# A four-layer graph network: segment sums with one product per tile, and attention scores spread by two wide products per tile

## The diff under test

In a sum pass the gathered rows land in a wider tile `both` of 128 + 17 (or 128 + 7) columns a row; ScalarE copies the edge's own columns beside them, one copy per group, and one product per tile takes both. In the attention pass the two halves of the scores and some powers of the edge's place in its window are packed into 16 columns per tile; one transpose per group turns four tiles of them, four ScalarE copies (one per head, with the rows of other heads scaled by 0) make a moving matrix of 64 x 512, and two products per tile with constant weights fill the bank: `pick_place` gives minus 2^100 times the squared distance between node and place, and `pick_score` adds the score. `cold`, its copy on ScalarE and the small products per head are gone. The constants are made at the start of the program. Cut to its core:

```diff
@@ constants
-    k.none4 = k.sb("none4", [P, H, P], BF16)
+    k.pick_score = k.sb("pick_score", [PKG, GT, P], BF16)
+    k.pick_place = k.sb("pick_place", [PKG, GT, P], BF16)
+    k.of_head = k.sb("of_head", [PKG, H])
...
-        e.tensor_scalar(k.none4[:, :, :], over(k.ident_b[:, :], H), NONE, None, ALU.mult).then_inc(s_cast, 1)
+        e.tensor_copy(node[:, :], node_i[:, :]).then_inc(s_cast, 1)
...
+        for t in range(GT):
+            at = t * diagonal
+            e.memset(flat[0][:, at:at + 2 * H], 1.0)
+            e.tensor_scalar(flat[1][:, at + 8:at + 9], node[:, :], 2 * FAR_OFF, None, ALU.mult)
+            e.memset(flat[1][:, at + 9:at + 11], -FAR_OFF)
+            e.tensor_scalar(flat[1][:, at + 11:at + 12], high[:, :], -FAR_OFF, None, ALU.mult)
+            e.tensor_scalar(flat[1][:, at + 12:at + 13], square[:, :], -FAR_OFF, None, ALU.mult)
+        for h in range(H):
+            e.memset(picks[:, 2, h, :, h:h + 1], 1.0)
+            e.memset(picks[:, 2, h, :, H + h:H + h + 1], 1.0)
...
+        e.tensor_copy(k.pick_score[:, :, :], turned[0][0:PKG, :, :])
+        e.tensor_copy(k.pick_place[:, :, :], turned[1][0:PKG, :, :])
+        e.tensor_copy(k.of_head[:, :], turned[2][0:PKG, :, 0])
...
+                m = e.transpose(turned[i][0:PKG, t, :], flat[i][:, t * PKG:(t + 1) * PKG], k.ident_b[:, :])
+            m.then_inc(s_turned, 1)
@@ attention_pass
-        cold = sb("cold", [P, 2, GT, P], BF16)
...
-        s_hi = sb("s_hi", [P, 2, GT * H], BF16)
-        s_lo = sb("s_lo", [P, 2, GT * H], BF16)
+        packed = sb("packed", [P, NREC, BT, PK], BF16)
+        square = sb("square", [P, 2, BT])
+        rows = sb("rows", [PKG, 2, H, P], BF16)
...
+        packed_t = k.psum[3][0:PKG, 320:320 + P // 2].bitcast(BF16)
...
+        def parts(g, lo, hi):
+            t = g % RG * GT
+            return packed[:, g // RG % NREC, t:t + GT, lo:hi]
...
+            e.memset(packed[:, :, :, 2 * H:], 1.0).then_inc(s_clear, 1)
...
         def scalar(e):
+            e.wait_ge(s_clear, 4)
             for g5, g3, g1 in steps((5, 3, 1)):
+                if g5 is not None and g5 % RG == 0:
+                    c = g5 // RG
+                    e.wait_ge(*st.loaded(g5))
+                    if c >= 2:
+                        e.wait_ge(s_place, 3 * (c - 1))
+                    place = st.recs[:, c % NREC, :, LOC]
+                    e.copy(packed[:, c % NREC, :, 8], place)
+                    e.activation(square[:, c % 2, :], place, ACT.Square).then_inc(s_place, 1)
+                    e.activation(packed[:, c % NREC, :, 9], place, ACT.Square).then_inc(s_place, 1)
...
-                if g3 is not None:
-                    e.wait_ge(s_hot, g3 + 1)
-                    if g3 >= 2:
-                        e.wait_ge(s_spread, 2 * (g3 - 1))
-                    e.activation(cold[:, g3 % 2, :, :], hot[:, g3 % 8, :, :], ACT.Copy, bias=1.0, scale=-1.0).then_inc(s_chill, 1)
...
                 if g5 is not None:
                     e.wait_ge(s_turn, g5 + 1)
+                    if g5 >= 2:
+                        e.wait_ge(s_pack_t, g5 - 1)
                     if g5 >= 4:
                         e.wait_ge(s_top_row, g5 - 3)
                     e.copy(hot_t[:, g5 % 4, :, :], turned).then_inc(s_flat, 1)
+                if g3 is not None:
+                    e.wait_ge(s_pack_t, g3 + 1)
+                    if g3 >= 2:
+                        e.wait_ge(s_spread, 2 * (g3 - 1))
+                    for h in range(H):
+                        i = e.activation(rows[:, g3 % 2, h, :], packed_t, ACT.Copy, scale=k.of_head[:, h:h + 1])
+                    i.then_inc(s_rows, 1)
 
         def tensor(e):
             e.wait_ge(s_keys, 16)
 
             def spreads(g, half):
-                b = g % 2
                 if half == 0:
-                    e.wait_ge(s_score, 4 * (g + 1))
-                    e.wait_ge(s_chill, g + 1)
+                    e.wait_ge(s_rows, g + 1)
                 if g >= 1:
                     e.wait_ge(s_reduce, 2 * (g - 1) + half + 1)
+                mine = rows[:, g % 2, :, :].rearrange("p h n -> p (h n)")
                 for t in (2 * half, 2 * half + 1):
-                    e.matmul(spread[:, t, :], cold[:, b, t, :], k.none4[:, :, :].rearrange("p h n -> p (h n)"),
-                             start=True, stop=False, skip_group_check=True)
-                    for h in range(H):
-                        c = t * H + h
-                        for s in (s_hi, s_lo):
-                            i = e.matmul(spread[:, t, h * P:(h + 1) * P], s[:, b, c:c + 1].to_broadcast([P, P]), k.ident_b[:, :],
-                                         start=False, stop=(h == H - 1 and s is s_lo), skip_group_check=True)
+                    e.matmul(spread[:, t, :], k.pick_place[:, t, :], mine, start=True, stop=False)
+                    i = e.matmul(spread[:, t, :], k.pick_score[:, t, :], mine, start=False, stop=True)
                 i.then_inc(s_spread, 1)
 
-            for g5, g4, g2, g1 in steps((5, 4, 2, 1)):
+            for g5, g4, g3, g2, g1 in steps((5, 4, 3, 2, 1)):
                 if g4 is not None:
                     at = windows_of(e, win, g4 * GT, GT)
                     e.wait_ge(s_flat, g4 + 1)
...
                 if g1 is not None:
                     e.wait_ge(s_top, (GT + 2) * g1 + GT + 1)
                     e.wait_ge(s_flat, min(g1 + 4, GROUPS))
+                    e.wait_ge(s_rows, min(g1 + 2, GROUPS))
                     if g1 >= 1:
                         e.wait_ge(s_below, g1)
                     for t in range(GT):
...
                         e.wait_ge(s_below, g5 - 3)
                     if g5 >= 1:
                         e.wait_ge(s_flat, g5)
+                    if g5 >= 3:
+                        e.wait_ge(s_rows, g5 - 2)
                     for t in range(GT):
                         i = e.transpose(turned[:, t, :], hot[:, g5 % 8, t, :], k.ident_b[:, :])
                     i.then_inc(s_turn, 1)
+                if g3 is not None:
+                    e.wait_ge(s_score, 4 * (g3 + 1))
+                    e.wait_ge(s_place, 3 * (g3 // RG + 1))
+                    if g3 >= 2:
+                        e.wait_ge(s_below, g3 - 1)
+                    if g3 >= 1:
+                        e.wait_ge(s_rows, g3)
+                    e.transpose(packed_t, parts(g3, 0, PK).rearrange("p t c -> p (t c)"), k.ident_b[:, :]).then_inc(s_pack_t, 1)
                 if g1 is not None:
                     e.wait_ge(s_mix, g1 + 1)
                     e.wait_ge(s_widen, g1 + 1)
...
 
...
             for g4, g3, g2, g1, g0 in steps((4, 3, 2, 1, 0)):
+                if g4 is not None and g4 % RG == 0:
+                    c = g4 // RG
+                    e.wait_ge(s_place, 3 * c + 2)
+                    e.tensor_tensor(packed[:, c % NREC, :, 10], square[:, c % 2, :], packed[:, c % NREC, :, 9], ALU.subtract).then_inc(s_place, 1)
...
                 if g3 is not None:
                     e.wait_ge(s_score, 4 * g3 + 2)
-                    if g3 >= 2:
-                        e.wait_ge(s_spread, 2 * (g3 - 1))
-                    e.tensor_copy(s_hi[:, g3 % 2, :], score[:, g3 % 4, :]).then_inc(s_score, 1)
+                    e.tensor_copy(parts(g3, 0, H), by_tile(score[:, g3 % 4, :])).then_inc(s_score, 1)
...
                 if g3 is not None:
                     e.wait_ge(s_score, 4 * g3 + 3)
-                    e.tensor_tensor(s_lo[:, g3 % 2, :], score[:, g3 % 4, :], s_hi[:, g3 % 2, :], ALU.subtract).then_inc(s_score, 1)
+                    e.tensor_tensor(parts(g3, H, 2 * H), by_tile(score[:, g3 % 4, :]), parts(g3, 0, H), ALU.subtract).then_inc(s_score, 1)
...
@@ sum_pass
     n_all = F + extra
     with ExitStack() as ctx:
         sb = scratch(k, ctx, f"sum_{side}")
-        st = Stream(k, side, sb("recs", [P, NREC, BT, COLS[side]]), sb("far", [P, RING, GT, F]))
+        both = sb("both", [P, RING, GT, n_all])
+        st = Stream(k, side, sb("recs", [P, NREC, BT, COLS[side]]), both[:, :, :, 0:F])
         hot = sb("hot", [P, RING, GT, P])
+        s_beside = k.sem(f"s_beside_{side}")
         win, p0 = k.win[side], k.passes * GROUPS
 
         def bank(g, t):
...
         def sync(e):
             for c in range(BLOCKS):
                 if c >= NREC:
-                    e.wait_ge(k.s_product, p0 + (c - NREC + 1) * RG)
+                    e.wait_ge(k.s_mark, p0 + (c - NREC + 1) * RG)
+                    e.wait_ge(s_beside, (c - NREC + 1) * RG)
+                    e.wait_ge(*st.gathered((c - NREC + 1) * RG - 1))
                 st.load(e, c)
 
         def gpsimd(e):
...
                 e.wait_ge(*st.gathered(g))
                 if g >= 4:
                     e.wait_ge(k.s_sum, GT * (p0 + g - 3))
+                e.wait_ge(s_beside, g + 1)
                 b = g % RING
                 for t in range(GT):
-                    e.matmul(bank(g, t)[:, 0:F], hot[:, b, t, :], st.far[:, b, t, :], start=True, stop=True)
```

(69 more changed lines are left out.)

## What the kernel has to compute

```python
# layer 0: attention over the edges that end in a node
a   = einsum('ehd,ehd->eh', q[src], k[dst]) / sqrt(32)     # 4 heads of 32
m   = segment_max(a, dst)                                  # per node and head
ex  = exp(a - m[dst]); sa = ex / segment_sum(ex, dst)[dst]
agg = segment_sum(v[src] * sa[:, :, None], dst)
# layer 1: relation-wise mean over both directions (not touched)
# layer 2: h = x[dst] + (edge_attr_16 @ W_edge + b_edge); agg = segment_sum(h, src)
# layer 3: msg = x[src] @ W + (edge_attr_6 @ We + be);    agg = segment_sum(msg, dst)
```

## Where the time went without the edit

| | us |
|---|---|
| time, median of 3 runs (lowest to highest) | 16602.53 (16602.01 to 16606.86) |
| the profiled execution: its own time | 16620.2 |
| the profiled execution: its span | 16618.5 |
| busy: PE, PEld | 10379.0, 8484.4 |
| busy: DVE, ACT, POOL | 8722.6, 2595.0, 11031.3 |
| attention pass: first to last gather start | 2252.5 to 6420.0 |
| sum pass of layer 2: first to last gather start | 11689.5 to 13776.8 |
| sum pass of layer 3: first to last gather start | 14293.7 to 16382.1 |

### Profiler output for the unedited kernel

One profiled execution on the slowest core, in us unless ns is written; L12 is line 12 of the kernel. 1 busy time (PEld: TensorE's weight loads), 2 busy tenths in 40 slices (PEclk: granted clock), 3 DMA queues, 4 the chain that ended last, 5 costly groups with the idle time before them and its releaser, 6 DMA issues. The chain is left out here.

```text
span 16618.5 us, 206200 instructions
## 1 busy us (share of the span) xinstructions
PE 10379.0 (62%) x60300; PEld 8484.4 (51%) x60300; DVE 8722.6 (52%) x26923; ACT 2595.0 (16%) x6666; POOL 11031.3 (66%) x11472
## 2 busy tenths in 40 slices
PE   7733357777777777555555455554677777777777
PEld 2200036666666665334444444443566664666666
DVE  8900037777777778775555555555333332333331
ACT  0011123333333332121111111111000001100000
POOL 4777777777777772027777777776677771477773
PEclk9955567888888887675555555555555555555555
DMA  2021122222222222232222322223222222222222
GB/s 77 10 55 52 51 64 63 63 63 63 63 64 63 64 62 58 93 108 58 57 57 57 55 62 62 61 62 54 63 62 61 62 62 48 74 57 58 58 57 40
DMA packets 689254, 1005.85 MB, mean 61 GB/s; under 512 B 233758, under 2 KB 487660, under 8 KB 688172
## 3 DMA queue, kind: packets, MB, share of 16 engines
q0 software_dynamic: 392896, 680.65, 17.6%
q1 hardware_dynamic: 295276, 312.01, 6.2%
HBM read 812.97 MB, written 178.86 MB: 60 GB/s over the span
## 5 line engine op out<-in xcount | busy, mean ns | idle before, releaser
L633 POOL DMA_INDIRECT far_rel_dst<-table_xw,recs_rel_dst x1664 | 1595.8, 959 | 1413.5 <-DMA recs_rel_dst<-rec_dst 906.4
L1479 DVE TENSOR_TENSOR acc<-banks,acc 128x145 f32 (+1 forms) x3328 | 1011.5, 304 | 2719.9 <-PE banks L1463 2357.5
L633 POOL DMA_INDIRECT far_sum_dst<-table_h,recs_sum_dst x1664 | 1582.2, 951 | 1023.2 <-DMA recs_sum_dst<-rec_dst 516.0
L633 POOL DMA_INDIRECT far_sum_src<-table_h,recs_sum_src x1664 | 1581.1, 950 | 649.7 <-issue 426.0
L633 POOL DMA_INDIRECT far_att<-table_qv,recs_att x1664 | 1614.7, 970 | 569.7 <-issue 502.9
L532 POOL DMA_INDIRECT rec_dst<-stage_dst_sort,row_dst_sort x1563 | 1522.4, 974 | 678.6 <-issue 475.5
L633 POOL DMA_INDIRECT far_rel_src<-table_xw,recs_rel_src x1664 | 1581.7, 951 | 535.0 <-issue 506.8
L1355 DVE TENSOR_TENSOR acc<-banks,acc 128x128 f32 x3328 | 969.8, 291 | 1689.2 <-PE banks L1310 1325.5
L740 POOL DMA_INDIRECT rec_src<-moved_att,row_src x1563 | 1533.5, 981 | 476.1 <-issue 458.7
L1462 PE MATMUL banks<-far_sum_src,hot_sum_src 128*128 128x128 f32 x3328 | 1285.0, 490 | 750.0 <-issue 581.6
L1462 PE MATMUL banks<-far_sum_dst,hot_sum_dst 128*128 128x128 f32 x3328 | 1284.9, 490 | 645.0 <-issue 581.0
(11 more groups left out here) (287 smaller groups left out, 22581.4 us busy)
## 6 DMA issues: line engine op xcount, KB each, us to landing
table_xw<-xw_rel_tables SPq DMA_DIRECT2D x98, 512.0 KB, 2.6
far_att<-table_qv,recs_att POOLq DMA_INDIRECT x1664
far_rel_dst<-table_xw,recs_rel_dst POOLq DMA_INDIRECT x1664
far_rel_src<-table_xw,recs_rel_src POOLq DMA_INDIRECT x1664
far_sum_src<-table_h,recs_sum_src POOLq DMA_INDIRECT x1664
far_sum_dst<-table_h,recs_sum_dst POOLq DMA_INDIRECT x1664
rec_dst<-stage_dst_sort,row_dst_sort POOLq DMA_INDIRECT x1563
rec_src<-moved_att,row_src POOLq DMA_INDIRECT x1563
```

The source lines that it names most:

```text
L633: e.indirect_dma_start(out=self.far[:, g % RING, t, :], out_offset=None, in_=table, in_offset=bass.IndirectOffsetOnAxis(ap=index, axis=0)) ...
L1479: e.tensor_tensor(acc[:, bass.ds(at[t], 1), :], bank(g0, t).unsqueeze(1), acc[:, bass.ds(at[t], 1), :], ALU.add).then_inc(k.s_sum, 1)
```

## Measured

The kernel now needs 0.6% more time.

The changed kernel takes 16705.72 us (median of 8 runs, 16700.35 to 16726.23), the kernel before in the same comparison 16607.97 us (8 runs, 16602.01 to 16618.1): a ratio of 1.006, 95% interval 1.0049 to 1.0071. It is 98 us slower. The prediction was 16599 us within 16565 to 16635, with a chance of 0.10 for slower.

A forecast was written before the change was run, and what follows sets the result against it. The prediction took GpSimd's back-to-back indirect DMAs to bound both the sum and attention passes, not the engines relieved. Its terms, -3 - 7 + 6, came to about -4 us: 16599 us, within 16565 to 16635 us.

The forecast's parts named there:

- 5 to 10 us back: Attention pass behind the last store, where VectorE sets the pace: at most 25 us of waits, an earlier spread may return 5 to 10.
- fewer products on PE don't shorten it: Attention pass: eight GpSimd DMAs make a group of 10.2 us, and less TensorE work does not shorten that group.
- the 1.279 us from DMA to DMA: Attention pass: GpSimd issues 782 DMAs in 1000 us, 1.279 us each, while PE is busy 742 us and DVE 715 us.
- the price that the sum passes might pay: Gathers into rows 580 or 540 bytes apart, or ScalarE's work, cost POOL 0.02 us more each: 67 us, 16670 us; slower 0.10.
- The 2 to 4 us expected from their ends: Sum passes: only the last group gains from the dropped second product, 1 to 2 us a pass, 2 to 4 us in both.
- The new constants: Program start: some dozens of chained small operations ahead of everything cost 4 to 8 us, an estimate.

## Afterwards

### Why the prediction was wrong

**The main cause.** Some 51 of the 89 us by which the profiled executions differ are GpSimd's indirect DMAs in the attention pass taking longer, because they now start more often while VectorE runs `mix`, a multiplication with both inputs in SBUF (one of the core's two on-chip memories) that takes 0.69 us. A DMA that starts inside it, with at least 0.15 us of it to come, is held, the longer the more is to come, and takes 1291 ns on average instead of 967; 237 did so after the change and 59 before. With the weight of `mix` read from PSUM instead (the other memory, in which TensorE's products stand), nothing else changed, 223 DMAs still started inside it but took 981 ns, and the kernel took 16635.67 instead of 16705.72 us. This agrees with a rule of the Trainium skill, page "SBUF — State Buffer", section "Who interferes with whom": a VectorE instruction with two SBUF inputs contends with a GpSimd instruction that reads SBUF, and the one that starts first goes first. Here the DMA reads its row numbers from SBUF; that this is the read that is held was not tested. The section's inference that such a multiplication spares DMAs issued by GpSimd does not hold for these.

**What moved `mix`.** The changed pass has 3572 PE records in 1000 us instead of 6254, and TensorE's granted clock fell from 0.84 to 0.60. After the change VectorE waits 2.7 us for the product ahead of `mix` where the clock just ahead is at the low level (199 of 366 groups from 2400 to 6200 us), and 0.7 us where it is full. Averaged over all groups this wait grew only from 1.9 to 2.0 us, but the median start of `mix` after its group's first multiplication (`qk`) went from 7.7 to 8.4 us, which is half of the 1.28 us from one DMA to the next. Before, 266 of 370 groups had their `mix` 0.15 to 0.45 us behind the start of a DMA, where it does no harm; after, 163 of 366 have it 0.9 to 1.2 us behind one, just ahead of the next. With as many dummy products put back as were taken out, the clock was 0.89, stores took 978 instead of 1008 ns, and the time fell to 16648.59 us. It is not the clock alone: with the same dummies placed behind that product the clock was 0.86 as well, and 217 DMAs started inside `mix` at 1263 ns (16681.25 us). And with half of the small products left out of the kernel before, the clock was 0.68 and the stores still took 979 ns. So the kernel before had a lucky place for `mix`, and a change to the order or speed of the work can lose it.

**The rest of the pass.** The prediction gave the stretch behind the last store 5 to 10 us back; it lost 29 us, since VectorE's wait for TensorE there went from 26.8 to 55.5 us. Most of that goes with the clock, which fell from 0.96 to 0.64 over this stretch: with the dummies behind the awaited product the clock there was 0.95, that wait 18.3 us, and the stretch 232.1 us instead of 253.8 (224.4 before). The prediction counted how many products TensorE has, and not that VectorE waits longer for the remaining ones when there are fewer: 3.17 us at a granted clock of 0.50 and 0.57 us at 1.00, in two groups of the changed kernel.

**The step that failed** is "fewer products on PE don't shorten it", read as "and don't lengthen it". That GpSimd bounds the pass was right before and after. But the 1.279 us from DMA to DMA was taken as a constant, while it contains holds that depend on when VectorE runs: 17 us in all before, 77 us after. The second step that failed is the 5 to 10 us back behind the last store, where 29 us were lost. A clue was in the rows: gathers took 970 ns in the attention pass against 950 in the sum pass. The prediction saw those 20 ns, but used them only as the price that the sum passes might pay for their row spacing or for ScalarE's copies (16670 us; slower had a chance of 0.10), and gathers there stayed at 950 ns. Some 7 of the 20 ns were holds by `mix`: 40 of the 1,664 gathers started inside it and took 1270 ns.

**What was right.** The sum passes gave and took nothing: gathers stayed at 950 ns, TensorE's saving went into its wait for rows, and with the new sum pass alone the ratio was 1.0003 (0.9993 to 1.0012). The 2 to 4 us expected from their ends can't be seen. The new constants were put at 4 to 8 us, and the first indirect store of the program starts 4.5 us later (191.9 and 196.4 us); only 0.7 us of this is left at the first gather of the attention pass, since the stores in between took 6 us less (1522.4 and 1516.4 us).

**What stays open.** The 7.8 us by which the rest of the profiled execution is longer lie inside its scatter: over the eight profiled executions this part took 10133 to 10161 us. The 5 us in the gathers of a relation pass that the change doesn't touch are holds of the same kind, by that pass's own comparison of two SBUF inputs (L1337 before, L1421 after): 26 gathers started inside it before and 51 after, and in the six experiments, with the same code there, 45 to 100. The medians differ by 98 us and the profiled executions by 89 because the profiled execution of the kernel before ran 12 us above its median and that of the changed kernel 3.5 us. Why the dummies leave `mix` in a good place in one order and a bad one in the other was read from the trace, not tested further.

### What to carry to other kernels

When an engine runs back to back, look at the spread of its instructions' lengths before calling them a constant: for those that are longer than the median, see what the other engines run when they start. Taking work from an engine off the critical path is not free of risk: its clock may fall (here from 0.84 to 0.60) and with it the timing of everything that waits for it. A multiplication of two SBUF operands beside GpSimd's indirect DMAs is a place to look at first; one operand in PSUM took 70 us off here.

### What was not expected of the hardware

- A VectorE multiplication of 128 x 512 with two SBUF inputs (0.69 us) lengthens an indirect DMA that starts inside it, up to 1.52 us from 0.97 us; two operations of the same length in this kernel with one SBUF input do not (957 and 958 ns). The sum pass shows it too: of the changed kernel's gathers between 12000 and 13600 us, 22 started inside the 0.68 us comparison that makes `hot` and took 1261 ns.
- Two SBUF inputs are not the only way to a hold. In the first 2200 us of the changed kernel 48 indirect stores started inside a VectorE comparison with a constant (L352, 128 x 1563 bf16, one SBUF input) and took 1228 ns, where the other stores there took 962 ns.
- Half of the small products left out of the kernel before made it no faster but slightly slower, 16627.27 against 16608.83 us (ratio 1.001, 1.0001 to 1.002), as the granted clock went from 0.84 to 0.68.
